# Graph layer on one core: node picks as three bf16 parts in one bf16 product from 21 nodes, three scatter tables for four, and 192 of 782 edge groups ordered by source for 160

**Profiler page.** One profiled execution on the slowest core, in us unless ns is written; L12 is line 12 of the kernel. 1 busy time (PEld: TensorE's weight loads), 2 busy tenths in 40 slices (PEclk: granted clock), 3 DMA queues, 4 the chain that ended last, 5 costly groups with the idle time before them and its releaser, 6 DMA issues. The chain is left out here.

```text
span 5210.6 us, 113198 instructions
## 1 busy us (share of the span) xinstructions
PE 4788.2 (92%) x33000; PEld 3572.2 (69%) x33000; DVE 4214.7 (81%) x15782; ACT 1933.3 (37%) x4190; POOL 4025.0 (77%) x2551
## 2 busy tenths in 40 slices
PE   5888899999999999999999999999999999999955
PEld 4566567777777777767777777777777777777633
DVE  6666788888888888888888888888888888888835
ACT  3455543434334333434333334343334332222212
POOL 3677777777777776778888888888888888888873
PEclk9999999999999999999999999999999999999977
DMA  9767765666566555566666666666666665555566
GB/s 331 167 126 124 125 128 106 109 107 110 99 118 110 107 105 104 105 114 112 110 109 114 109 111 107 122 117 111 113 111 112 105 116 88 86 91 88 82 126 231
DMA packets 927910, 621.22 MB, mean 119 GB/s; under 512 B 586089, under 2 KB 807274, under 8 KB 926771
## 3 DMA queue, kind: packets, MB, share of 16 engines
q1 hardware_dynamic: 465148, 477.31, 31.5%
q0 software_dynamic: 359184, 86.77, 27.5%
q10 hardware_dynamic: 102980, 49.90, 3.5%
HBM read 451.83 MB, written 161.80 MB: 118 GB/s over the span
## 5 line engine op out<-in xcount | busy, mean ns | idle before, releaser
L1278 POOL DMA_INDIRECT flow<-flow_sb,slot_u x2488 | 3938.0, 1583 | 1004.0 <-issue 668.0
L1221 ACT ACTIVATE hidden<-ps_h 128x512 f32<-128x512 f32 x782 | 467.1, 597 | 2156.2 <-PE ps_h L1174 2156.2
L1115 PE MATMUL ps_s<-tile_sb,hot 128*128 128x193 bf16 x11454 | 1196.9, 250 | 0.6 <-DVE hot L982 0.2
L982 DVE TENSOR_SCALAR hot<-count,offset 128x512 bf16<-128x512 uint16 (+1 forms) x3426 | 1077.9, 373 | 4.8
L1115 PEld LDWEIGHTS ps_s<-tile_sb,hot 128*128 128x128 bf16 x11454 | 1017.5, 101 | 86.7 <-issue 47.5
L1161 PE MATMUL ps_z<-w_second,hidden 128*128 128x128 f32 x6256 | 934.3, 294 | 0.0
L1161 PEld LDWEIGHTS ps_z<-w_second,hidden 128*128 128x128 f32 x6256 | 781.3, 196 | 181.2 <-issue 181.2
L1000 DVE SCALAR_TENSOR_TENSOR both<-ps_z,col 128x512 f32<-128x512 f32 x782 | 535.7, 685 | 435.0 <-PE ps_z L1161 433.9
L1183 PEld LDWEIGHTS ps_f<-message,same 128*128 128x128 f32 x4976 | 655.1, 192 | 301.7 <-issue 296.1
L1171 PE MATMUL ps_h<-maskedT,w_edge 128*128 128x512 f32 x1564 | 834.4, 616 | 0.0
L1174 PE MATMUL ps_h<-onehot,window 128*128 128x512 f32 x1564 | 802.3, 595 | 0.0
(11 more groups left out here) (123 smaller groups left out, 3337.8 us busy)
## 6 DMA issues: line engine op xcount, KB each, us to landing
keys_sb<-row_keys SPq DMA_DIRECT2D x622, 256.0 KB, 3.6
edges_sb<-in_edge_attr SPq DMA_DIRECT2D x782, 128.0 KB
window<-proj SPq DMA_DIRECT2D x782, 64.0 KB
order_sb<-order_keys SPq DMA_DIRECT2D x160, 256.0 KB
flow<-flow_sb,slot_u POOLq DMA_INDIRECT x2488
stash<-in_order ACTq DMA_DIRECT2D x160, 196.0 KB
tile_sb<-stash SPq DMA_DIRECT2D x80, 392.0 KB, 4.0
parts<-flow SPq DMA_DIRECT2D x56, 448.0 KB, 8.2
```

The source lines that it names most:

```text
L982: nc.vector.tensor_scalar(hot[:, u % HOT, 0:unit["width"]], keep["count"][:, 0:unit["width"]], offset[:, c % 2, at:at + 1], None, ALU.is_e ...
L1115: last = nc.tensor.matmul(ps_s[:, q % 3, side * SPAN:(side + 1) * SPAN], hot[:, u % HOT, b * P:(b + 1) * P], tile_sb[:, unit["lot"] % FIN, ...
L1221: act.activation(hidden[:, b % 2, :], ps_h[:], ACT.Relu).then_inc(hidden_made, 1)
L1278: pool.indirect_dma_start(out=tables[t], out_offset=bass.IndirectOffsetOnAxis(ap=slot_u[:, k % 4, t:t + 1], axis=0), in_=flow_sb[:, k % 4, ...
```

**Starting point.**

| | before |
|---|---|
| median of 3 runs | 5215.34 us (5215.2 to 5220.03) |
| the profiled execution, its time | 5212.39 us |
| its span in the trace | 5210.6 us |
| TensorE busy (matmul) | 4788.2 us, 92% |
| VectorE busy | 4214.7 us, 81% |
| GpSimd busy | 4025.0 us, 77% |
| ScalarE busy | 1933.3 us, 37% |

**Reference program.**

```python
# 12,500 nodes, 400,000 edges sorted by dst; features 64, hidden 128, all float32
h = relu(layernorm(x))
row, col = src, dst
edge_in = concatenate([h[col], edge_attr], axis=1)
flow_out = segment_sum(mlp2(edge_in, Wo1, bo1, Wo2, bo2) * (row < col), row, num_segments=12500)
flow_in = segment_sum(mlp2(edge_in, Wi1, bi1, Wi2, bi2) * (row > col), row, num_segments=12500)
flow = concatenate([flow_in, flow_out], axis=1)
return x + mlp2(flow, Wn1, bn1, Wn2, bn2)      # mlp2(h, ..) = relu(relu(h @ W1 + b1) @ W2 + b2)
```

**Modification.** The projection is stored as three bf16 parts (the rounded value, the rounded rest, the rest of that) instead of one float32 number. A window holds 21 nodes: 21 x 2 directions x 3 parts are 126 rows of one bf16 product with a bf16 one-hot matrix, in place of a float32 product over 128 rows. `prepare` makes the parts on ScalarE, VectorE and GpSimd, and its loops are unrolled and its steps interleaved otherwise. The four tiles of a scattered group go in turn to three tables, so that a scatter waits for the third one before it instead of the fourth. 192 groups in six batches are sorted, with other spacings, and 590 are scattered. The node phase adds three tables, on VectorE alone. The repair phase, which runs only on inputs that break the assumptions of the fast path, is fitted to the new layout.

```diff
-WINDOW = 64
+WINDOW = 21
+PICKS = 2 * 3 * WINDOW
 EPS = 1e-5
-EARLY = 36
-LATE = 12
+EARLY = 27
+LATE = 9
 CLEARING = 3
-
-SPACING = (3, 4, 4, 5, 5)
+TABLES = 3
+
+SPACING = (3, 3, 4, 4, 4, 4)
...
-    proj = dram("proj", (sh.padded, 2 * HID))
+    proj = dram("proj", (sh.slots, PARTS * HID), BF16)
...
-    tables = [dram(f"flow{t}", (sh.slots + P, FEAT)) for t in range(TILES)]
+    tables = [dram(f"flow{t}", (sh.slots + P, FEAT)) for t in range(TABLES)]
...
+            def third(s):
+                pool.wait_ge(second_made, s + 1)
+                pool.tensor_tensor(proj_parts[:, s % 2, :, 2, :], proj_rest[:, s % 2, :, :],
+                                   proj_parts[:, s % 2, :, 1, :], ALU.subtract).then_inc(third_made, 1)
...
+            def first_part(s):
 
                 for part, tiles in enumerate((slice(0, FIRST), slice(FIRST, STEP))):
                     act.wait_ge(proj_done, 2 * s + part + 1)
-                    if part == 0 and (not isinstance(s, int) or s >= 2):
-                        act.wait_ge(proj_stored[r], turn * 16)
-                    act.activation(proj_sb[:, r, tiles, :].rearrange("p t n -> p (t n)"),
-                                   ps_proj[:, tiles.start * 2 * HID:tiles.stop * 2 * HID],
-                                   ACT.Copy).then_inc(proj_copied, 1)
-                act.wait_ge(proj_copied, 2 * s + 2)
-                lot = STEP * 2 * HID
-                act.dma_start(proj.rearrange("(p j) n -> p (j n)", j=J)[:, bass.ds(s * lot, lot)],
-                              proj_sb[:, r, :, :].rearrange("p t n -> p (t n)")).then_inc(proj_stored[r], 16)
-
-            def body(turn):
-                for r in range(2):
-                    s = turn * 2 + r
-                    if not isinstance(s, int) or s + 1 < steps:
-                        relu_nodes(s + 1, 1 - r)
-                    step(s, r, turn)
-            relu_nodes(0, 0)
-            run_turns(act, turns, body)
-
-            for b in range(NB):
+                    if part == 0 and s >= 2:
+                        act.wait_ge(proj_stored[s % 2], s // 2 * 16)
+                    act.activation(proj_parts[:, s % 2, 2 * tiles.start:2 * tiles.stop, 0, :],
+                                   ps_proj[:, tiles.start * 2 * HID:tiles.stop * 2 * HID]
+                                   .rearrange("p (m h) -> p m h", h=HID), ACT.Copy).then_inc(proj_copied, 1)
+
+            def second_part(s):
+                act.wait_ge(proj_rest_made, 2 * s + 2)
+                act.activation(proj_parts[:, s % 2, :, 1, :], proj_rest[:, s % 2, :, :],
+                               ACT.Copy).then_inc(second_made, 1)
+
+            def store(s):
+                act.wait_ge(third_made, s + 1)
+                lot = 2 * STEP * PARTS * HID
+                act.dma_start(proj.rearrange("(p m) n -> p (m n)", p=P)[:, s * lot:(s + 1) * lot],
+                              proj_parts[:, s % 2, :, :, :].rearrange("p m k h -> p (m k h)")
+                              ).then_inc(proj_stored[s % 2], 16)
...
+            def rest_of(s):
+
+                for part, tiles in enumerate((slice(0, FIRST), slice(FIRST, STEP))):
+                    dve.wait_ge(proj_copied, 2 * s + part + 1)
+                    if part == 0 and s >= 2:
+                        dve.wait_ge(third_made, s - 1)
+                    m = slice(2 * tiles.start, 2 * tiles.stop)
+                    nc.vector.tensor_tensor(proj_rest[:, s % 2, m, :],
+                                            ps_proj[:, tiles.start * 2 * HID:tiles.stop * 2 * HID]
+                                            .rearrange("p (m h) -> p m h", h=HID),
+                                            proj_parts[:, s % 2, m, 0, :], ALU.subtract).then_inc(proj_rest_made, 1)
...
-        window = sb("window", [P, 4, HID])
+        window = sb("window", [P, 4, HID], BF16)
         col = sb("col", [P, 4, FIELDS])
         masked = sb("masked", [P, 2, TILES, 2, FEAT])
-        onehot = sb("onehot", [P, 2, GROUP])
+        onehot = sb("onehot", [P, 2, GROUP], BF16)
...
-                    sp.dma_start(window[:, r, :],
-                                 proj[bass.ds(first, WINDOW), :].rearrange("n (d h) -> (n d) h", d=2)
-                                 ).then_inc(window_in[r], 16)
+                    sp.dma_start(window[0:PICKS, r, :],
+                                 proj.rearrange("(n d) c -> n (d c)", d=2)[bass.ds(first, WINDOW), :]
+                                 .rearrange("n (m h) -> (n m) h", h=HID)).then_inc(window_in[r], 16)
...
-                        for t in range(TILES):
-                            dve.wait_ge(added[t], 16 * (k - 3))
+                        for c in range(TABLES):
+                            dve.wait_ge(added[c], landed(c, TILES * (k - 3)))
...
-                    nc.tensor.matmul(ps_h[:], window[:, b % 4, :], onehot[:, b % 2, :],
+                    nc.tensor.matmul(ps_h[:], window[0:PICKS, b % 4, :], onehot[0:PICKS, b % 2, :],
...
-                        for t in range(TILES):
-                            act.wait_ge(added[t], 16 * (k - 3))
+                        for c in range(TABLES):
+                            act.wait_ge(added[c], landed(c, TILES * (k - 3)))
...
                 for t in range(TILES):
-                    if k:
-                        pool.wait_ge(added[t], 16 * k)
+                    turn, c = divmod(TILES * k + t, TABLES)
+                    if turn:
+                        pool.wait_ge(added[c], 16 * turn)
                     pool.indirect_dma_start(
-                        out=tables[t],
+                        out=tables[c],
                         out_offset=bass.IndirectOffsetOnAxis(ap=slot_u[:, k % 4, t:t + 1], axis=0),
                         in_=flow_sb[:, k % 4, t, :], in_offset=None, compute_op=ALU.add,
-                    ).then_inc(added[t], 16)
-            for t in range(TILES):
-                pool.wait_ge(added[t], 16 * plan.n_scattered)
+                    ).then_inc(added[c], 16)
+            for c in range(TABLES):
+                pool.wait_ge(added[c], landed(c, TILES * plan.n_scattered))
...
-        parts = sb("parts", [P, RING, TILES, LOT])
-        pairs = sb("pairs", [P, 2, 2, LOT])
+        parts = sb("parts", [P, RING, TABLES, LOT])
+        pairs = sb("pairs", [P, 2, LOT])
...
                     sp.wait_ge(front_made, s - RING + 1)
-                    sp.wait_ge(back_made, s - RING + 1)
-                for t in range(TILES):
+                    sp.wait_ge(tables_added, s - RING + 1)
...
-        @block.gpsimd
-        def _(pool):
-            def back(turn, k):
-                s, r, r4 = turn * 4 + k, k % 2, k % RING
-                pool.wait_ge(parts_in[r4], (turn + 1) * (16 * TILES))
-                if not isinstance(s, int) or s >= 2:
-                    pool.wait_ge(flow_added, s - 1)
-                pool.tensor_tensor(pairs[:, r, 1, :], parts[:, r4, 2, :], parts[:, r4, 3, :],
-                                   ALU.add).then_inc(back_made, 1)
-            run_steps_of_four(pool, 0, back)
...
-                    nc.vector.tensor_tensor(pairs[:, r, 0, :], parts[:, r4, 0, :], parts[:, r4, 1, :],
+                    nc.vector.tensor_tensor(pairs[:, r, :], parts[:, r4, 0, :], parts[:, r4, 1, :],
                                             ALU.add).then_inc(front_made, 1)
                     dve.wait_ge(front_made, s + 1)
-                    dve.wait_ge(back_made, s + 1)
                     if not static or s >= 2:
                         dve.wait_ge(flow_tr, s - 1)
-                    nc.vector.tensor_tensor(flow[:, r, :, :].rearrange("p t n -> p (t n)"), pairs[:, r, 0, :],
-                                            pairs[:, r, 1, :], ALU.add).then_inc(tables_added, 1)
+                    nc.vector.tensor_tensor(flow[:, r, :, :].rearrange("p t n -> p (t n)"), pairs[:, r, :],
+                                            parts[:, r4, 2, :], ALU.add).then_inc(tables_added, 1)
```

The new function that the waits call:

```diff
+def landed(c, n):
+
+    return 16 * ((n - 1 - c) // TABLES + 1) if n > c else 0
```

More of the change, by code:

```diff
@@ L368, in prepare @@
         wide_all = sb("wide_all", [1, 1])
-        order_r = sums[:, J // 2:J // 2 + SB * GROUP // FEAT, :].rearrange("p j f -> p (j f)").rearrange(
+        order_r = sums[:, 64:64 + SB * GROUP // FEAT, :].rearrange("p j f -> p (j f)").rearrange(
             "p (b e) -> p b e", b=SB)
@@ L411, in prepare @@
         proj_copied = sem("proj_copied")
+        proj_rest_made = sem("proj_rest_made")
+        second_made = sem("second_made")
+        third_made = sem("third_made")
+        slots_made = sem("slots_made")
         proj_stored = [sem(f"proj_stored{r}") for r in range(2)]
@@ L432, in prepare @@
         N_CONST = 9
+        COLS_FROM = 6
         zeros = keep["zeros"]
@@ L503, in _, with norm @@
             pool.wait_ge(rstd_made, 1)
-            def norm(turn):
-                for r in range(2):
-                    s = turn * 2 + r
[L508 to L516, removed]
-            for b in range(NB):
```

(191 more changed lines are left out.)

90 lines of the change are left out of this document (43 added, 47 removed).

**Outcome.** Slower: a run takes 2.3% more time than it did.

The changed kernel takes 5341.09 us (median of 4 runs, 5317.55 to 5350.03) against 5216.33 us before: 1.0231 times as long, 95% interval 1.0196 to 1.0266. It is slower by 125 us, where 5,020 us was forecast.

The account below looks back on a forecast made before the run. The prediction took GpSimd's scatters, paced by their landing, as the bound: 160 start + 4,720 scatters + 105 node phase + 35 for TensorE or VectorE behind = 5,020 us, with 4,840 to 5,170 us holding it 8 times in 10.

Parts of the forecast that it names:

- the start at 160 us: Before the first scatter: the preparation was taken to keep its old length, 160 us.
- the edge phase at 4,755 us: First to last scatter: 4,720 us of scatters plus about 35 us of stretches with TensorE or VectorE behind.
- the end at 105 us: After the last scatter: a node phase of 115 us less some 10 us for the table not read.
- The landing that was to set the scatters' pace: Edge phase, three tables: a scatter's usual landing of 5.7 us exceeds the 5.55 us of issuing three.
- Three scatters take about 5.7 + 0.3 us: Edge phase: 2.0 us per scatter, so 2360 scatters take 4,720 us, against 4,935 us before.
- stretches in which TensorE or VectorE is behind: Term added to the forecast time for these two engines holding things up: about 35 us.
- Neither would then hold the kernel much above 4,800 us: TensorE near 4,550 us and VectorE near 4,450 us of work were to leave GpSimd setting the pace.
- The prediction's alternative: Edge phase, landings near 5.0 us: issue rate of 1.85 us holds, engines' sum near 4,850 us is the limit.
- The pick: Edge phase, TensorE: 802 us of matmul becomes a bf16 product of at most 305 us, saving about 500 us.
- the sixth batch: Edge phase: adds about 240 us of sums by unit on TensorE and 215 us of one-hot building on VectorE.

**Why the prediction was wrong.**

The main cause of the measured outcome, a kernel slower by 125 us, is the preparation: the first scatter starts 127.4 us later, and the whole span is 122.4 us longer. The edge phase, first to last scatter, is 14.0 us longer, less than it varies between kernels with the same edge work (30 us), and the node phase, with a table less to load, 19.0 us shorter. The prediction set the start at 160 us, as before, the edge phase at 4,755 us and the end at 105 us; measured were 287.7, 4948.9 and 96.4 us. So two steps failed: the preparation, put at its old length, makes 128 us of the miss, and an edge phase that was to win 180 us and won nothing makes 194 us.

**The preparation was not priced at all.** The diff shows its cost: a step that was one copy and a store became first part, rest, second part and third part on ScalarE, VectorE, ScalarE and GpSimd, through two buffers, with the store at the end of the chain and the next step's normalisation behind GpSimd's subtraction. In the trace the 14 stores of the projection follow each other every 5.2 us on average before, and every 14.6 us after (tile views of what is stored: count, duration in ns, first and last start in us), first before, then after:

```profile
L566 ACTq DMA_DIRECT2D proj<-proj_sb x14: 338/342/378, 43.8 to 110.8; - x14
```

```profile
L587 ACTq DMA_DIRECT2D proj<-proj_parts x14: 338/339/378, 56.7 to 246.1; - x14
```

These are 67.0 and 189.4 us, so the loop grew by 122 us, while the transfers of the stage amount to 43.6 MB against 43.2 MB. With only ScalarE's order changed, so that one step's subtraction and store run beside the next step, the kernel took 5290.4 us, 51 us less than the change, and its first scatter started at 238.7 us for 287.7. So the order of the loop is shown as a cause for 49 of the 127 us; the rest lies in steps of 8 to 14 us that stayed longer than the old ones, and was not taken apart by a run.

GpSimd's subtraction is one of the longest links, beside the store, which lands 4.6 us (median) after its issue. It takes 4.54 us on average (3.57 us at least) for 1,792 columns; VectorE's subtraction of that size, with one input from the accumulators, takes 2.09 us. The Trainium skill ("GPSIMD Engine Reference", section 3.1, Elementwise — side-by-side cycle accounting) gives a two-input elementwise operation as 1.96 times as long on GpSimd as on VectorE, and advises VectorE. The trace comes near it, with 1.7 times at the least and 2.2 times on average, operations that VectorE held up included.

**The landing that was to set the scatters' pace was read from the wrong line.** "Three scatters take about 5.7 + 0.3 us" took a landing from a view of the flow tables that holds the scatters and the 12 transfers that clear the tables. It belongs to the clears: their 12 transfers alone give the same 5.0, 5.7 and 8.2 us, and the view of the scatters' own line shows no landing. In the changed kernel scatters with work waiting follow each other every 1.86 us, not 2.0, with three tables:

```profile
3000.50 1.55 POOL L1347 DMA_INDIRECT flow<-flow_sb,slot_u  x1 [0.30 <-issue]
3002.36 1.55 POOL L1347 DMA_INDIRECT flow<-flow_sb,slot_u  x1 [0.30 <-issue]
3004.22 1.55 POOL L1347 DMA_INDIRECT flow<-flow_sb,slot_u  x1 [0.30 <-issue]
3006.07 1.56 POOL L1347 DMA_INDIRECT flow<-flow_sb,slot_u  x1 [0.30 <-issue]
```

GpSimd waits 81.5 us in all for scatters to land (47.1 us before), and with four tables put back the kernel took 5337.77 us against 5341.09. At a mean of 1.60 us and 0.30 us to the next, 2360 scatters take about 4,480 us by themselves, where 4,720 us were forecast. The Trainium skill ("Perfetto Trace Analysis", section DMA Instruction — SWDGE (GPSIMD)) says that the profiled window of such a transfer ends when its descriptors are written, not when the data has landed. The trace has nothing against it: the window is 1.55 us, and no landing is listed for it.

**The edge phase does not follow GpSimd alone.** The average scatter takes 4948.9 / 2360 = 2.10 us because GpSimd waits 462.4 us for flows to scatter (279.7 us before). The prediction allowed 35 us for stretches in which TensorE or VectorE is behind. That the mean lies near the forecast's 2.0 us is luck: the scatters' own pace was put some 240 us too long, and the waits some 430 us too short. "Neither would then hold the kernel much above 4,800 us" (TensorE near 4,550 us of work, VectorE near 4,450) was the step that failed: it took busy sums as times. The prediction's alternative, an issue rate of 1.85 us with the engines' sum near 4,850 us as the limit, had the rate right and the limit wrong in the same way.

In the changed edge phase TensorE is busy 4460 of 4950 us, and the other 490 us are mostly waits in its fixed order, 394 of them for VectorE's masked features. VectorE in turn waits 332 us there for TensorE's second layer. With the bias product of the second layer left out, TensorE's busy time in the edge phase fell by 380 us, and the kernel took 5107.24 us, 234 us less; with the pick's one-hot matrix built over 8 of its 512 columns, VectorE's fell by 97 us, and the kernel took 5280.81 us, 60 us less. Each cut was worth about 60% of the work that it took (57% and 46% of it from first to last scatter, where 30 us of spread leave the second rough). So TensorE and VectorE, which the prediction had put out of the way, hold the pace together, each waiting for the other; neither does so alone.

**The pick and the sixth batch were sized right and added up wrong.** The pick fell by 499 us on TensorE (about 500 forecast), the sums by unit rose by 229 us on TensorE (240) and the one-hot building by 206 us on VectorE (215). The prediction left out that the pick's one-hot matrix, now bf16, takes less of VectorE too: 288.8 us for 400.3. In time of the edge phase these pieces are worth less or more than that. The bf16 pick, with the rest of the change, wins 63.4 us of it with five batches and 268.7 us with six (each to some 30 us). The sixth batch costs 282.7 us with the old pick, in a run that changed little else (5492.34 us), and still 77.4 us with the new one; the change without it took 5257.99 us. The prediction counted the sixth batch as a gain of 128 scatters and put its cost on two engines that it held to have room, since it had GpSimd as the limit.

Where the 499 us went with six batches can be read from the edge phase in the windows view (window, its length, busy us and instructions of PE, PEld, DVE, ACT and POOL, granted clock, DMA share, GB/s). First the kernel with the old pick and six batches:

```profile
157.10:5376.00 5218.90, 4863.26 (x34799) 3676.89 (x34798) 4280.56 (x16381) 1981.61 (x4434) 3736.19 (x2360) 0.98 0.60 106
```

and the changed kernel, with the new pick and six batches:

```profile
287.70:5238.00 4950.30, 4459.99 (x34037) 3512.79 (x34035) 4179.95 (x16401) 1989.54 (x4440) 3787.10 (x2360) 0.96 0.62 106
```

TensorE's busy time falls by 403 us: 496 us less for the pick, and some 90 us more for other products, most of which take 1 to 2.5% longer (the edge product 627 ns a part for 614) at a granted clock of 0.96 for 0.98. Its idle time grows from 356 to 490 us, almost all for the masked features (265.1 to 394.0 us). What is left, 269 us, is the time won.

With five batches GpSimd stands in the way sooner. A scatter occupies it 1.60 us and 0.30 us pass to the next, so 2488 of them need at least 4,730 us; the phase took 4871.5 us, and GpSimd waited only 129.6 us for flows, while VectorE waited 381.4 us for scatters to land (71.9 us with six). This was already so in the kernel before: 518 scatters in the 1,000 us from 2200 us on, at 1.58 + 0.31 us, are 980 us, where the prediction took GpSimd's 821 busy us as less than TensorE's 967. No run took GpSimd's time away, so this limit is read from rows and not shown by a run.

**What to carry to other kernels.**

Price every stage that a change touches, also one that takes 3% of the span: a preparation that grows from one copy to four dependent operations on three engines through two buffers costs its latency times its steps, whatever the busy rows say. Before a duration is used, see which instructions its view holds, and count the gap between issues as part of an engine's time. Where two engines in a fixed order wait for each other, a saving on either is worth only part of itself, here between an eighth and some 60%, so measure two coupled changes as a square. Read in the trace what a cut really took before judging what it was worth: two cuts that were meant to take 0.3 us a group took 0.49 and 0.12 us.

**What was unexpected of the hardware.**

GpSimd's subtraction took 7.04 us while VectorE ran an operation with two inputs from on-chip memory, in the timeline of GpSimd and then that of VectorE (changed kernel):

```profile
66.83 7.04 POOL L526 TENSOR_TENSOR proj_parts<-sums,proj_parts 128x1792 bf16<-128x1792 f32 x1 [11.93 <-ACT proj_parts L581]
...
84.68 3.57 POOL L526 TENSOR_TENSOR proj_parts<-sums,proj_parts 128x1792 bf16<-128x1792 f32 x1 [9.91 <-ACT proj_parts L581]
```

```profile
66.56 3.88 DVE L738 SCALAR_TENSOR_TENSOR src_i<-dst_i,out_r 128x3584 f32<-128x3584 int32 x1
...
84.41 3.88 DVE L740 TENSOR_REDUCE dmin<-dst_i 128x7 f32<-128x3584 int32 x1
```

Beside a reduction of the same length, with one input, it took 3.57 us: the first took 3.47 us more, and the two-input operation ran beside it for 3.61 us. In the kernel with only ScalarE's order changed it took 5.42 us, 1.85 us more, beside the last 1.99 us of such an operation. So it lost about as long as the two ran together.

In the preparation TensorE's granted clock fell from a mean of 0.94 to 0.73, between its levels of 2.4 and 1.2 GHz, as the time of its work was stretched from 68 of 132 us to 97 of 261 us. The transposes of a step took 1.70 us at 55.0 us, after TensorE had been idle for 10.2 us, where they had taken 0.93 us at 40.3 us, right behind other products.
